# Squared-score tiles as weights: attention's outputs and their sums in one product

### What does this kernel compute?

```python
q = _feature_map(q, gamma, beta) * D ** (-0.5)     # layer norm over 128 features
k = _feature_map(k, gamma, beta)
attn = jnp.einsum('bqhd,bkhd->bhqk', q, k) ** 2
attn = jnp.where(mask, attn, 0.0)                  # causal
o = jnp.einsum('bhqk,bkhd->bqhd', attn, v)
z = jnp.sum(attn, axis=-1)
o = o / (jnp.swapaxes(z, 1, 2)[..., None] + EPS)
...
x = x + o.reshape(b, t, H * D) @ Wo.T + ffn(xn)    # ffn: two ternary matmuls with a gate
```

### Which lines change?

The squared scores of a tile (128 keys by 128 queries) become the stationary operand, and the values, stored with a column of ones behind each 128 features (rows of 130 in memory, 129 of them used), move. One product then gives 128 queries' outputs with queries on the partitions, and their sum in column 129. The 8 query tiles of a head lie in three PSUM banks (3, 3 and 2 tiles). VectorE adds the small constant to the sums, takes their reciprocals and multiplies; the outputs, now query by feature, are transposed on TensorE once a head, 8 tiles into one bank, copied out by VectorE and stored. The logarithm and exponential on ScalarE go, and so do the sum banks.

```diff
+VD = 130
...
-    vsc = dtmp("vsc", [H, 128, NT, 128])
+    vsc = dtmp("vsc", [H, 128, NT, VD])
...
-    vt = [sb(f"vt{i}", 512, BF16, es_2) for i in range(4)]
+    vt = [sb(f"vt{i}", 4 * VD, BF16, es_2) for i in range(4)]
...
-    o_ps = [ps(f"o_ps{i}", es_p2) for i in range(2)]
-    z_ps = [ps(f"z_ps{i}", es_p2) for i in range(2)]
+    o_ps = [ps(f"o_ps{i}", es_p2) for i in range(3)]
+    ot_ps = ps("ot_ps", es_p2, BF16)
...
+    O_TILES = [(0, 1, 2), (3, 4, 5), (6, 7)]
+    O_LAST = {2: 0, 5: 1, 7: 2}
+
+    def o_at(c):
+        return c // 3, (c % 3) * VD
...
             u, w = UX[x], width(n, half)
-            first, last = j == 0 and slot == 0, j == 4 * half + 3 and slot == 3
+            te.wait_ge(act.h, at["s_read", x])
+            te.wait_ge(s_v[n % 4].h, at["v", n])
+            if j == 0 and slot == 0:
+                start_outputs(h, half)
+            tiles = list(range(4 * half + 4 - w // 128, 4 * half + 4))
             if diag(n, half):
-                te.wait_ge(pool.h, at["mask", u])
-            else:
-                te.wait_ge(act.h, at["s_read", x])
-            te.wait_ge(s_v[n % 4].h, at["v", n])
-            if first:
-                te.wait_ge(dve.h, at["qsq", h, half])
-                if h:
-                    te.wait_ge(dve.h, at["O", h - 1, half])
-                te.matmul(z_ps[half][:], eps_bf[:], qsq[h % 2][:, half * 512:(half + 1) * 512],
-                          start=True, stop=False)
-            te.matmul(o_ps[half][:, 512 - w:512], vt[n % 4][:, slot * 128:(slot + 1) * 128],
-                      s2[u % NS2][:, 0:w], start=first, stop=last)
-            ins = te.matmul(z_ps[half][:, 512 - w:512], ones_bf[:], s2[u % NS2][:, 0:w], start=False, stop=last)
+                tiles = tiles[1:] + tiles[:1]
+            for c in tiles:
+                if c == j:
+                    te.wait_ge(pool.h, at["mask", u])
+                bank, col = o_at(c)
+                lo = w - (4 * half + 4 - c) * 128
+                ins = te.matmul(o_ps[bank][:, col:col + HD + 1], s2[u % NS2][:, lo:lo + 128],
+                                vt[n % 4][:, slot * VD:slot * VD + HD + 1], start=False, stop=(c == j and slot == 3 and j in O_LAST))
             at["o", u] = pe.did(ins)
...
+        def start_outputs(h, half):
+            te.wait_ge(dve.h, at["qsq", h, half])
+            for c in range(4 * half, 4 * half + 4):
+                bank, col = o_at(c)
+                if c % 3 == 0 and h:
+                    te.wait_ge(dve.h, at["O", h - 1, bank])
+                te.matmul(o_ps[bank][:, col:col + HD + 1], qsq[h % 2][:, c * 128:(c + 1) * 128],
+                          eps_bf[:, 0:HD + 1], start=(c % 3 == 0), stop=False)
+
+        def transpose_o(h):
+            te.wait_ge(dve.h, at["O", h, 2])
+            if h:
+                te.wait_ge(dve.h, at["ot_out", h - 1])
+            for c in range(NOWN):
+                ins = te.transpose(ot_ps[:, c * 128:(c + 1) * 128], oq[:, c * 128:(c + 1) * 128], ident[:])
+            at["ot", h] = pe.did(ins)
...
+            if x in SHARE and n % NG == 1 and i == 0 and n > NG:
+                transpose_o(n // NG - 1)
...
-        def normalise(h, half):
-            v.wait_ge(act.h, at["rz", h, half])
-            v.wait_ge(pe.h, at["z", h, half])
+        def normalise(h, bank):
+            k, c0 = len(O_TILES[bank]), O_TILES[bank][0]
+            o = o_ps[bank][:, 0:k * VD].rearrange("p (c d) -> p c d", d=VD)
+            r = st1[:, c0:c0 + k]
+            v.wait_ge(pe.h, at["z", h, bank])
+            own()
+            did(v.tensor_single_scalar(r.rearrange("p (c d) -> p c d", d=1), o[:, :, HD:HD + 1], ZEPS, ALU.add))
+            own()
+            did(v.reciprocal(r, r))
+            if h and bank == 0:
+                v.wait_ge(pe.h, at["ot", h - 1])
+            own()
+            at["O", h, bank] = did(v.tensor_tensor(
+                oq[:, c0 * 128:(c0 + k) * 128].rearrange("p (c d) -> p c d", d=128), o[:, :, 0:HD],
+                r.unsqueeze(2).to_broadcast([128, k, HD]), ALU.mult))
+
+        def turned(h):
+            v.wait_ge(pe.h, at["ot", h])
             if h:
-                v.wait_ge(s_ow[half].h, at["ow", h - 1, half])
+                v.wait_ge(s_ow.h, at["ow", h - 1])
             own()
-            at["O", h, half] = did(v.tensor_tensor(osb[half][:], o_ps[half][:], rz[:], ALU.mult))
+            at["ot_out", h] = did(v.tensor_copy(oT[:], ot_ps[:]))
...
             if j == 0 and h:
-                normalise(h - 1, 1)
+                normalise(h - 1, 2)
+            if j == 2 and h:
+                turned(h - 1)
             if j == 4:
                 normalise(h, 0)
+            if j == 7:
+                normalise(h, 1)
...
-        def reciprocal_z(h, half):
-            sc.wait_ge(pe.h, at["z", h, half])
...
-            did(sc.activation(lnz[:], z_ps[half][:], ACT.Ln, bias=ZEPS))
-            own()
-            at["rz", h, half] = did(sc.activation(rz[:], lnz[:], ACT.Exp, scale=-1.0))
```

More of the change, by code:

```diff
@@ L112, in build_nc @@
     s_v = [sem(f"s_v{i}") for i in range(4)]
-    s_ow = [sem("s_ow0"), sem("s_ow1")]
+    s_ow = sem("s_ow")
     s_osb = sem("s_osb")
@@ L136, in build_nc @@
     ones_bf = sb("ones_bf", 128, BF16)
-    eps_bf = sb("eps_bf", 128, BF16)
+    eps_bf = sb("eps_bf", VD, BF16)
     ones_f = sb("ones_f", 128)
@@ L179, in build_nc @@
     gnw_s = xf[1]
-    vst = [sb(f"vst{i}", 4 * 512, BF16, es_1) for i in range(2)]
+    vst = [sb(f"vst{i}", 16 * VD, BF16, es_1) for i in range(2)]
     xnb = [sb(f"xnb{i}", DM, BF16, es_1) for i in range(2)]
@@ L202, in build_nc @@
     ksq = [sb(f"ksq{i}", 512, BF16, es_2) for i in range(2)]
-    vt = [sb(f"vt{i}", 512, BF16, es_2) for i in range(4)]
+    vt = [sb(f"vt{i}", 4 * VD, BF16, es_2) for i in range(4)]
     s2 = [sb(f"s2{i}", 512, BF16, es_2) for i in range(6)]
-    lnz = sb("lnz", 512, F32, es_2)
-    rz = sb("rz", 512, F32, es_2)
-    osb = [sb(f"osb{i}", 512, BF16, es_2) for i in range(2)]
+    oq = sb("oq", 1024, BF16, es_2)
+    oT = sb("oT", 1024, BF16, es_2)
     es_p2 = ExitStack()
@@ L477, in load_v, with store_o @@
             at["v", n] = s_v[n % 4].did(sp.dma_start(out=vt[n % 4][:], in_=vsc[h, :, 4 * j:4 * j + 4, :]), 16)
[L479 to L482, removed]
+        def store_o(h):
+            sp.wait_ge(dve.h, at["ot_out", h])
+            at["ow", h] = s_ow.did(sp.dma_start(out=osc[h], in_=oT[:]), 16)
         for n in range(3):
@@ L498, in sync_program @@
                 load_w(4 * (h + 1) + j + 2)
[L499 to L502, removed]
+            if j == 3 and h:
+                store_o(h - 1)
             if n == 15 * NG + 2:
@@ L511, in sync_program @@
                 at["dnw"] = s_dnw.did(sp.dma_start(out=dnw_s[:], in_=dnwin), 16)
-        store_o(H - 1, 1)
+        store_o(H - 1)
         def store_h(it):
@@ L519, in store_h @@
                 out=hgscr[s][:, g * 512:(g + 1) * 512], in_=hgb[it % 4][:]), 16)
-        for k in range(2):
-            sp.wait_ge(s_ow[k].h, s_ow[k].n)
+        sp.wait_ge(s_ow.h, s_ow.n)
         sp.wait_ge(pe.h, at["p2_mm"])
@@ L786, in output @@
                 at["v_free", n] = pe.n
-            if last:
-                at["z", h, half] = pe.n
+            if slot == 3 and j in O_LAST and diag(n, half):
+                at["z", h, O_LAST[j]] = pe.n
+        def start_outputs(h, half):
[13 more added lines that the diff above has]
+            at["ot", h] = pe.did(ins)
         for key in JOBS[0:4]:
@@ L810, in tensor_program @@
         te.wait_ge(dve.h, at["O", H - 1, 0])
+        te.wait_ge(dve.h, at["O", H - 1, 1])
         for it in range(NCH):
@@ L821, in tensor_program @@
             at["gate", it] = pe.did(ins)
+            if it == 0:
+                transpose_o(H - 1)
             if it >= 3:
                 te.wait_ge(dve.h, at["h", it - 3])
-            elif it == 2:
-                te.wait_ge(dve.h, at["O", H - 1, 1])
             for f in range(16):
@@ L834, in tensor_program @@
         te.wait_ge(s_osb.h, at["osb"])
-        te.wait_ge(act.h, at["act_p2"])
+        te.wait_ge(dve.h, at["ot_out", H - 1])
         for it in range(4 * NOWN):
@@ L901, in vector_program @@
         for a, val in ((consts[:, 0:1], EPS), (consts[:, 1:2], ZEPS), (consts[:, 2:3], CR),
-                       (consts[:, 3:4], -CR), (consts[:, 4:5], EPS * EPS), (ones_bf[:], 1.0), (eps_bf[:], EPS),
+                       (consts[:, 3:4], -CR), (consts[:, 4:5], EPS * EPS), (ones_bf[:], 1.0), (eps_bf[:], 0.0),
                        (ones_f[:], 1.0), (wabs_g[:], 0.0), (wabs_d[:], 0.0), (ssqh[:], 0.0), (mxh[:], 0.0)):
-            at["memset"] = did(v.memset(a, val))
+            did(v.memset(a, val))
+        for i in range(2):
+            did(v.memset(vst[i].ap().rearrange("p (g d) -> p g d", d=VD)[:, :, HD:VD], 1.0))
+        own()
+        at["memset"] = did(v.memset(eps_bf[:, HD:HD + 1], EPS))
         xv = xnT.ap().rearrange("p (j f c) -> p j f c", j=NG, f=16)
@@ L1008, in projected @@
```

(11 more changed lines are left out.)

### Where does the old version spend its time?

How to read it: one execution, slowest core, us unless ns; L and a number is a source line. 1 busy time by engine, 2 the same in 40 slices (tenths; PEclk the granted TensorE clock), 3 DMA queues, 4 the chain that set the end, 5 groups by cost and what they waited for, 6 DMA issues and landing times.

```text
span 2647.7 us, 48362 instructions; the slowest of 8 cores (2628.1 to 2647.7 us)
## 1 busy us (share of the span) xinstructions
PE 2520.0 (95%) x13186; PEld 1194.9 (45%) x13186; DVE 1614.7 (61%) x2147; ACT 1225.6 (46%) x2158; POOL 460.3 (17%) x807
## 2 busy tenths in 40 slices
PE   5898988889999999999999979999999998899999
PEld 2444444434444444444444434444444444444444
DVE  4566144526777777777775447766777635665554
ACT  1455233334555555555555564544454424443332
POOL 0000000002333333332333331111111100011110
PEclk8999999999999999999999989999999999999999
DMA  8989755565555555555552287555565557877664
GB/s 195 285 288 302 174 172 192 183 185 167 166 160 160 163 164 159 161 166 162 166 161 62 74 265 256 198 189 190 177 202 198 180 136 215 227 239 222 205 208 153
DMA packets 184378, 498.13 MB, mean 188 GB/s; under 512 B 19136, under 2 KB 64576, under 8 KB 178240
## 3 DMA queue, kind: packets, MB, share of 16 engines
q1 hardware_dynamic: 142224, 332.49, 39.8%
q0 software_dynamic: 41904, 162.55, 20.6%
HBM read 450.92 MB, written 60.82 MB: 193 GB/s over the span
## 4 chain that ended last, share of the span: by engine, by line
PE 80%; DMA 10%; DVE 5%; issue 2%; ACT 2%; SPq 1%; DVEq 0%; ACTq 0%; POOL 0%; POOLq 0%
PE j_ps L734 16%; PE gps L819 12%; PE d_ps L867 11%; PE ups L829 11%; PE v_ps L704 6%; PE s_ps L759 5%; PE o_ps L781 5%; PE z_ps L783 5%; DMA wfp<-gwt_r 4%; PE j_ps L737 4%; DMA xf<-xfull 4%; PE wops L845 3%; DMA hgr<-hgscr 1%; DVE bst L920 1%; DVE xf L952 1%
## 5 line engine op out<-in xcount | busy, mean ns | idle before, releaser
L1337 ACT ACTIVATE s<-s_ps,rk 128x512 bf16<-128x512 f32 (+3 forms) x768 | 442.8, 580 | 331.9 <-PE s_ps L759 307.0
L734 PE MATMUL j_ps<-xnT,wkf 128*128 128x512 bf16 x2048 | 556.1, 379 | 1.1 <-ACT vst L1259 1.1
L704 PE MATMUL v_ps<-wvb,xnT 128*128 128x512 bf16 x2048 | 467.3, 389 | 30.7 <-ACT vst L1259 17.2
L622 POOL TENSOR_TENSOR s<-s,maskb 128x128 bf16<-128x128 bf16 x512 | 306.0, 601 | 734.3 <-ACT s L1337 720.6
L704 PEld LDWEIGHTS v_ps<-wvb,xnT 128*128 128x128 bf16 x2048 | 202.7, 100 | 278.1 <-issue 57.3
L819 PE MATMUL gps<-terng,xqT 128*128 128x512 bf16 x1408 | 320.5, 381 | 0.2 <-issue 0.2
L829 PE MATMUL ups<-ternu,xqT 128*128 128x512 bf16 x1408 | 318.3, 379 | 0.0
L867 PE MATMUL d_ps<-dtern,hqT 128*128 128x512 bf16 x1408 | 305.7, 380 | 2.0 <-DVE hqT L1201 2.0
L734 PEld LDWEIGHTS j_ps<-xnT,wkf 128*128 128x128 bf16 x2048 | 195.1, 97 | 173.1 <-issue 2.5
L759 PE MATMUL s_ps<-qT,kT 128*128 128x512 bf16 (+3 forms) x768 | 249.9, 325 | 18.5 <-ACT rk L1331 8.9
L781 PE MATMUL o_ps<-s,vt 128*128 128x512 bf16 (+3 forms) x768 | 250.1, 326 | 2.4 <-POOL s L622 2.1
(11 more groups left out here) (117 smaller groups left out, 2732.1 us busy)
## 6 DMA issues: line engine op xcount, KB each, us to landing
wfp<-gwt_r SPq DMA_DIRECT2D x176, 512.0 KB, 5.5
wfp<-gwt_r POOLq DMA_DIRECT2D x176, 512.0 KB, 4.8
wfp<-dwt_r SPq DMA_DIRECT2D x88, 512.0 KB, 5.1
wfp<-dwt_r POOLq DMA_DIRECT2D x88, 512.0 KB, 5.9
xf<-xfull SPq DMA_DIRECT2D x32, 1024.0 KB, 9.2
hgscr<-hgb SPq DMA_DIRECT2D x88, 256.0 KB, 2.4
hgr<-hgscr SPq DMA_DIRECT2D x88, 256.0 KB, 4.5
vsc<-vst SPq DMA_DIRECT2D x32, 512.0 KB, 6.5
```

Source lines behind the costliest of these rows:

```text
L622: at["mask", u] = pool.did(po.tensor_tensor(s2[u % NS2][:, 0:128], s2[u % NS2][:, 0:128], maskb[:, slot * 128:(slot + 1) * 128], ALU.mult))
L704: ins = te.matmul(v_ps[i % 4][:], xv[:, j, f, s * 128:(s + 1) * 128], wvb[m % 2][:, f * 512:(f + 1) * 512], start=(f == 0), stop=(f == 15))
L734: ins = te.matmul(j_ps[c % 2][:], wkf[h % 2][:, f * 128:(f + 1) * 128], xv[:, j, f, :], start=(f == 0), stop=(f == 15))
L1337: at["s_read", x] = did(sc.activation(s2[u % NS2][:, 0:w], s_ps[x % 2][:, 0:w], ACT.Square, scale=rk[:, c + slot:c + slot + 1]))
```

### How fast was the old version?

| what | value |
|---|---|
| time, median of 3 | 2658.19 us (2651.09 to 3043.62) |
| the profiled execution's own time | 2649.25 us |
| its span, slowest core | 2647.7 us |
| spans of the 8 cores | 2628.1 to 2647.7 us |
| granted TensorE clock, mean by core | 0.984 to 0.987 |
| busy: TensorE, VectorE, ScalarE, GpSimd | 95%, 61%, 46%, 17% |
| chain that ended last | TensorE 80%, DMA 10%, VectorE 5%, ScalarE 2% |
| chain, by line | outputs (L781) 5%, sums (L783) 5%, key projections (L734) 16% |

### What was expected?

The prediction took TensorE to set the pace in attention: 2,653 us, less 113 us of products given back, plus 25 us for VectorE's lateness, made 2,565 us, range 2,538 to 2,612.

### Faster or slower?

Run time went down by 1.6%.

The changed kernel takes 0.984 of the time of before (95% interval 0.982 to 0.987): about 42 us of some 2,654 us. Its median of 20 runs is 2629.8 us (2601.78 to 2923.9) against 2663.36 us (2649.16 to 3063.8). These medians hold runs in which one die had a lower clock; the ratio leaves them out. The profiled execution took 2614.52 us, its span is 2613.0 us, and the spans of the eight cores are 2579.8 to 2613.0 us.

What follows compares the result with a forecast made beforehand.

Steps and rivals of the forecast that it cites:

- the term of the products: Attention on TensorE: 255 us of twice-streamed squared-score tiles become 142 us of short products at 0.056 us, giving back 113 us.
- I take off 25 us for that: Attention: 25 us of the gain lost as VectorE's key eviction and square run late behind weight folds, a head's first four blocks.
- The way to no gain: Attention: VectorE's queue, late in every block, holds the stage near 945 us, ending at 2,632 us; within 2% given 0.14.

Runs made afterwards that it cites:

- run 1: Not a follow-up run: these are words of "each stored run 1,040 bytes", a stretch of bytes in memory; 1,024 bytes before.

### Why was the prediction right in its first half and wrong in its size?

Forecast were 2,565 us (2,538 to 2,612) and a gain of 88 us; measured is a ratio of 0.984, about 42 us. Taken off the 2,653 us that the forecast started from, this gives 2,611 us, just inside the upper edge of the range.

**The direction and the term of the products were right.** It was said that a tile of squared scores, streamed twice before at 0.1075 us, would cost 0.056 us as a weight load with 129 moving columns, as the transposes of the first stage did, and that TensorE would get back 113 us. After the change three such products follow each other in 0.17 us, 0.057 us each, and the products alone give back 6.98 us a head, 112 us. In the blocks of a head where no weights are folded, TensorE runs at the sum of its products, and the gain is there in full.

**The step that failed is "I take off 25 us for that".** It named one cause, VectorE late in the blocks that fold weights, and sized it by a guess. Attention lost 51 us of the 112: a head fell by 3.80 us, from 60.31 to 56.51, where the products alone give 6.98. The main cause is one that the forecast had not seen: gaps ahead of the scores (the products of keys and queries), made mostly by waits in TensorE's own queue that were already met. These gaps grew from 0.92 to 2.87 us a head, 1.95 of the 3.18 lost; with half of the waits left out, and the same products, they fell to 0.58 us. Each wait holds the queue for about 0.1 us. By an estimate for a fold block's narrowest step, of one tile, six waits take 0.64 us beside 0.54 us of products, where five had taken 0.53 us beside 0.59 us before; that this is why they now show is argued and was not tested.

The cause that was named is real and smaller: VectorE, which now runs with hardly an idle gap in the blocks that fold weights, kept TensorE waiting for the squared keys 0.53 us a head, 0.01 before. The two hide each other. With the waits left out, the wait for the squared keys rose to 1.72 us and a head fell by only 1.14 us; with VectorE's sums shortened alone it fell by 0.65 us; with both by 2.62 us, 42 us in 16 heads of the 51 lost. (The shortened sums leave work out, so this shows the cause and is no kernel to use.) The last 0.6 us a head were not traced to an experiment; most of it stands where the next head waits for the scaling of the last bank (0.70 us against 0.26 before).

**A term was missing.** The sum looked at attention alone. Rows of 130 values instead of 128 make each stored run 1,040 bytes instead of 1,024, in a stage where the DMA engines were busy 0.87 and 0.81 of the time (100 to 200 and 200 to 300 us, before). Put into the kernel before without anything else, they made it 1.0041 times as long (1.0005 to 1.0076) and let attention begin 14 us later; with the whole change it began 17 us later, and 10 to 18 us later in the other kernels that hold the change. The diff shows these rows, and no line of the sum priced them.

**The way to no gain** was told as VectorE's queue, late in every block, holding the stage near 945 us and the kernel at 2,632 us. The stage took 902 us. VectorE's squared keys held TensorE up in one of the eight blocks of a head, the fourth, and not in every block.

**ScalarE** was left out of the sum, and as the kernel stands that cost little: with its squares halved a head fell by 0.16 us. That is not because it plays no part. The halving took the gaps ahead of the scores from 2.87 to 1.59 us, and the wait for the squared keys rose from 0.53 to 1.32 us instead; with VectorE's sums shortened as well, the halving was worth 0.93 us a head (55.86 to 54.93). Only with fewer waits and VectorE out of the way it brought nothing (53.95 against 53.89).

### What carries over to other kernels?

When a change takes work from the engine that sets the pace, add up for the same block what each other engine does in it, in order, and what the engine's own queue has to pass between two products; before the change, a stage average of 74% busy hid four of a head's eight stretches in which VectorE stood idle for only 0.1 to 1.3 us of 7.5 to 9.1. Two limits of like size can hide each other, so taking one away alone undervalues both: shorten them singly and together, and look at where the idle time goes and not at the total alone. A wait that an earlier wait already covers is worth leaving out. And price what a change does to data laid out for it elsewhere: two more values in a row of 128 cost the stage that writes them.

### What did the runs show of the hardware?

A wait in TensorE's queue that is already met is not free. The trace shows waits that follow each other 0.106 us apart (median), before the change and after it. Leaving out one of three shortened the distance between two short products by 0.09 us, and two of three by 0.26 us; 2,144 waits less took 1.14 us off a head, some 18 us in all, with the same products. Where TensorE was not held up and had long products, nothing of it was to be seen: at one such place before the change, with five waits among them, the one-column products started at 1001.33 us, the next outputs at 1001.43 and the score behind their sums at 1001.86, 0.10 and 0.43 us apart, which is the work itself.

Weight loads of 128 columns, one for each product, cost next to nothing beside 129 moving columns: 0.056 to 0.057 us a product in all, where 129 columns at the pace of the 512-column products (0.2155 us) would take 0.054 us.
